# Products of zeros on TensorE in front of five layer norms' transposes and two short products of a perceiver block

### What does this kernel compute?

```python
x = x + cross_attention_8_heads(layernorm(x), ctx_1024)      # context 2 x 4096 x 256
x = x + window_and_latent_attention(layernorm(x))            # 16 heads, windows of 64
x = x + dense_moe(layernorm(x), gate_w, w1, b1, w2, b2)      # 8 experts, top 2, all computed
x = x + cross_attention_16_heads(layernorm(x), ctx_1024)
x = x + rwkv(layernorm(x))                                   # token mix, wkv scan, gate
x = x + chunked_moe(layernorm(x), Wr, W1, W2)                # tokens sorted by expert, 8 chunks

def _layernorm(x, axis=-1, eps=1e-05):
    m = jnp.mean(x, axis=axis, keepdims=True)
    v = jnp.var(x, axis=axis, keepdims=True)
    return (x - m) / jnp.sqrt(v + eps)
```

### Which lines change?

TensorE's program gets a helper that multiplies the zero tile with itself, repeated to 512 columns, into PSUM that nobody reads at that time. It is called with 18 products in front of the wait for `xn` in the layer norms of stages 2 to 6 (openings 1 to 5; `LN[0]` has none), and with 14 in front of each of two waits in the last stage. No other engine's program is changed.

```diff
+            def idle_products(dst, count):
+
+                for _ in range(count):
+                    mm(dst, zeros[:], bc(zeros[:], 1, 4), start=True, stop=True)
+
             def layer_norm(n):
                 ln = LN[n]
+                if n:
+                    idle_products(score[1][:, 512:1024], 18)
                 pe.wait_ge(ln["xn"], ln.n("xn", TT))
                 for f in range(2):
                     for t in range(TT):
@@ chunk_mixture
                 pe.wait_ge(cm["trc"], cm.n("trc", 1))
                 logits(cm, 5, gate_w)
 
+                idle_products(bank[1][:], 14)
                 pe.wait_ge(cm["c"], cm.n("c", 1))
                 pe.wait_ge(cm["iota"], cm.n("iota", 1))
 
                 mm(bank[3][:, 0:32], before, comb.rearrange("p t e -> p (t e)"), start=True, stop=True)
                 mm(bank[3][:, 32:64], ones[:], comb.rearrange("p t e -> p (t e)"), start=True, stop=True).then_inc(cm["c"], 1)
 
+                idle_products(bank[1][:], 14)
                 pe.wait_ge(cm["xl"], cm.n("xl", 1))
                 for t in range(TT):
                     pe.wait_ge(cm["pa"], cm.n("pa", t + 1))
```

### What did one profiled run look like?

The page is one execution under the profiler, slowest core; times in us unless marked ns, Lnnn a source line. Parts: engine busy times, 40 slices in busy tenths (PEclk is TensorE's granted clock), DMA queues, the critical chain, the costliest instruction groups (busy, mean ns, idle before and its releaser), DMA issues. The chain is left out here.

```text
span 1665.3 us, 25832 instructions
## 1 busy us (share of the span) xinstructions
PE 1492.9 (90%) x9887; PEld 1108.7 (67%) x9887; DVE 1042.8 (63%) x1604; ACT 738.7 (44%) x986; POOL 508.7 (31%) x640
## 2 busy tenths in 40 slices
PE   7979999999999979799998879998998999983498
PEld 5768787877877658699996645555664554441397
DVE  5865657666663457566666987777767775037631
ACT  4535555554444335434441115555554556841120
POOL 1003534353557630000003005444444445820000
PEclk9989999999999989699998989999999999986699
DMA  4432433333333100132232222111212200000272
GB/s 166 153 107 81 128 121 121 111 117 96 96 112 86 32 28 1 51 102 92 85 101 76 84 93 77 54 50 52 76 53 76 74 29 1 2 26 0 101 229 86
DMA packets 68767, 134.25 MB, mean 81 GB/s; under 512 B 8962, under 2 KB 39220, under 8 KB 68660
## 3 DMA queue, kind: packets, MB, share of 16 engines
q1 hardware_dynamic: 68468, 132.74, 24.4%
q10 hardware_dynamic: 192, 0.05, 0.0%
HBM read 98.64 MB, written 17.30 MB: 70 GB/s over the span
## 5 line engine op out<-in xcount | busy, mean ns | idle before, releaser
L887 ACT ACTIVATE P<-score 128x1024 f32<-128x1024 f32 x256 | 255.2, 1023 | 171.2 <-PE score L1359 171.2
L667 POOL CAST st<-ef 32x512 fp32r<-32x512 f32 x384 | 234.0, 609 | 315.2 <-PE score L1359 270.6
L2023 DVE TENSOR_REDUCE mx<-bank 128x1 f32<-128x512 f32 x384 | 247.3, 686 | 102.4 <-PE bank L1374 100.9
L1359 PE MATMUL score<-qs,st 97*128 97x512 f32 x512 | 174.2, 430 | 5.1 <-DMA qs<-shift 3.9
L1896 DVE TENSOR_REDUCE mx<-bank 128x1 f32<-128x512 f32 x192 | 123.6, 685 | 74.8 <-PE bank L1174 66.0
L626 POOL TENSOR_TENSOR sum<-sum,P 128x512 f32<-128x512 f32 x82 | 108.4, 1322 | 184.3 <-ACT P L801 184.3
L801 ACT ACTIVATE P<-score 128x1024 f32<-128x1024 f32 x128 | 129.4, 1024 | 69.2 <-PE score L1160 66.9
L1374 PE MATMUL bank<-ef,qm 128*128 128x512 f32 x384 | 142.1, 431 | 19.0 <-DVE mx L2023 14.2
L1124 PE MATMUL bank<-w_split,c_hi 128*128 128x256 f32 x768 | 147.3, 292 | 0.6 <-ACT v L897 0.6
L1390 PE MATMUL bank<-P,v 128*17 128x256 f32 x2048 | 137.0, 388 | 0.0
L1359 PEld LDWEIGHTS score<-qs,st 97*128 97x128 f32 x512 | 84.7, 191 | 74.5 <-ACT P L887 33.2
(11 more groups left out here) (358 smaller groups left out, 2652.2 us busy)
## 6 DMA issues: line engine op xcount, KB each, us to landing
c_hi<-split_ctx SPq DMA_DIRECT2D x48, 512.0 KB, 3.3
c_lo<-split_ctx SPq DMA_DIRECT2D x48, 512.0 KB, 4.8
w<-k SPq DMA_DIRECT2D x128, 128.0 KB, 3.6
arena<-in_L_ffn_W SPq DMA_DIRECT2D x16, 1024.0 KB, 5.4
c_in<-in_ctx SPq DMA_DIRECT2D x16, 512.0 KB, 3.9
split_ctx<-c_hi SPq DMA_DIRECT2D x16, 512.0 KB, 3.6
split_ctx<-c_lo SPq DMA_DIRECT2D x16, 512.0 KB, 4.8
w1raw<-in_L_ffn_w SPq DMA_DIRECT2D x8, 1024.0 KB, 4.9
```

Of the source, the lines that this page charges most:

```text
L667: pool.tensor_copy(st1[32 * block:32 * block + 32, k, :], ef1[rows, g % ERING, part, :].bitcast(F32)).then_inc(a[f"st{k}"], 16)
L887: act.activation(P1[:, index % PRING, :], score[n % 2][:], ACT.Exp).then_inc(a["p"], 1)
L1359: last = mm(score[n % 2][:, 512 * j:512 * j + 512], st1[0:97, pair, 128 * k:128 * k + 128], qs1[0:97, u % 2, 2 * pair:2 * pair + 2, :], st ...
L2023: v.tensor_reduce(mx1[:, u % 2, i, n:n + 1], bank_of(a, g + 1, f"m{n}")[:], AX.X, ALU.max).then_inc(a["red"], 1)
```

### How long did it take before?

| | us |
|---|---|
| median of 3 runs (lowest to highest) | 1664.59 (1664.46 to 1668.33) |
| the profiled execution's own time | 1667.36 |
| its span in the trace | 1665.3 |
| TensorE busy | 1492.9 (90%) |
| VectorE busy | 1042.8 (63%) |
| ScalarE busy | 738.7 (44%) |
| GpSimd busy | 508.7 (31%) |

### What was expected?

The prediction took slow TensorE work behind the five openings, at a lapsed clock, as what others wait for. Its savings came to about 14 us, taken as 11.5 for cover by other engines, giving 1653 us, range 1646 to 1660.

### Did it help?

Run time went down by 0.92%.

| | before | after |
|---|---|---|
| median of 5 runs, us | 1665.62 | 1653.05 |
| lowest to highest, us | 1664.46 to 1668.33 | 1650.90 to 1657.16 |
| span of the profiled execution, us | 1665.3 | 1652.3 |
| mean granted clock of TensorE | 0.948 | 0.963 |

The ratio of the times is 0.9908, with a 95% interval of 0.9886 to 0.9931: the kernel is faster by about 0.9%.

A forecast was written before the change was run, and what follows sets the result against it.

The forecast's parts named there:

- Length of the products: At openings 1, 3, 4 and 5, 18 products last some 4.1 us at full clock, inside the 5.97 us idle stretch.
- The strongest way to a slower kernel: At the five openings zero products don't raise the clock or it lapses first; time near 1680 us, chance of slower 0.05.
- The sum by opening: Savings at the five openings and in the last stage, about 14 us, taken as 11.5 for cover by other engines.
- Opening 1, forecast 3.4: Start of the second stage: transposes save 1.0 us, slow projections 2.4 (half of about 4.8), together 3.4.
- Opening 2, forecast 2.8: Start of the dense experts: transposes 1.0 us, logits 1.8, first expert about 1, less an overrun of 1: 2.8.
- Opening 3, forecast 2.5: Second cross attention: half of 8 us is 4, less an overrun of 0.5 and some cover by other engines: 2.5.
- Opening 4, forecast 1.9: Start of rwkv: transposes save 1.0 us, weight transposes about 0.9; the clock probably lapses again before the projections.
- Last stage, forecast 3.6: Opening 5: 1.0 + 1.8 us for transposes and logits; second group speeds the permuting products, 0.8; first group gains nothing.

### Why was the prediction right, and where its terms were off?

Forecast: 1653 us, range 1646 to 1660, which was 11.5 us of savings from a median of 1664.59 us. Measured: 1653.05, from 1665.62 over five runs. Opening 1 is below the layer norm that begins the second stage, and so on to opening 5 at the sixth and last.

**Main cause.** While VectorE and ScalarE form a layer norm, TensorE had nothing to do for up to 6 us, and its granted clock fell from 1.0 (2.4 GHz) to 0.5 (1.2 GHz), so that the transposes and what follows ran at half speed. Eighteen products of zeros in that stretch hold the clock or bring it back: at the first opening the ten microseconds behind the idle stretch went from a clock of 0.66 to 1.00. With the same number of products at the same places, but 16 columns wide in place of 512, the ratio to the kernel before was 0.9987 (0.9970 to 1.0004); with the wide products at the layer norms alone it was 0.9914 (0.9888 to 0.9941), as with everything (0.9908). It is the work in the gap that pays, and the layer norms' gaps are where it pays.

The Trainium skill (page "TensorE: Matmul & The Clock Gate", section "HAM oscillation — how this bites in real kernels") tells of the same pattern, a wait that re-throttles TensorE so that the next work starts cold. The trace of the kernel before agrees: at opening 4 the clock was 0.94 from 1485.4 to 1488.0 us and 0.50 from 1488.4 to 1491.0, and the transposes began at 1491.41. Windows of the kernel before:

```profile
1485.40:1488.00 2.60, 0.04 (x1) 0.00 (x0) 2.38 (x11) 0.00 (x0) 0.00 (x0) 0.94 0.35 91
1488.40:1491.00 2.60, 0.00 (x0) 0.00 (x0) 1.29 (x5) 1.23 (x2) 0.00 (x0) 0.50 0.87 260
```

**Length of the products.** I took 4.1 us for 18 at full clock, from permuting products 0.23 us apart. Measured: 4.06 us at openings 1, 4 and 5, and 4.05 at 3. At opening 2, which starts at half clock, I took 6 us with an overrun of about 1; it was 5.06 to 5.43 us in three traces, and in the full change the transposes started only 0.05 us after the last normalised tile, so nothing overran there. At opening 3, where the products start behind 12 transposes of weights, they held the transposes back by about 0.2 us, for 0.5 forecast. The strongest way to a slower kernel, that such products don't raise the clock, didn't happen: at opening 2 the clock was 0.50 at their start before and 0.80 over their stretch. The Trainium skill (page "TensorE: Matmul & The Clock Gate", section "Wait — 56ns, not 53.3ns?") has 426.7 ns at half and 215.7 ns at full clock between starts of 512-column matmuls. The trace agrees: at opening 2 the weight loads of the first products start 0.42 to 0.43 us apart, and at full clock 18 products last 4.06 us, of which the last one has 0.38, so the starts are 216 ns apart.

**The sum by opening** was right in mechanism and off in size. The terms came to 14 us, taken down to 11.5; the traces show 9.0 from the first opening on. This is one trace of each kernel. In the three traces without wide products at the layer norms that part took 1077.6 to 1081.1 us, in the three with them 1069.6 to 1072.1, so the gain is clear and its size is not known to a microsecond.

- Opening 1, forecast 3.4. The transposes gave 0.85 (1.94 to 1.09) and the projections 2.2 (9.29 to 7.10), so VectorE took up the first latent scores 3.13 us sooner after the statistics began (23.42 for 26.55). Only 1.49 was left at the stage's end. Among the attention units the clock lapses briefly in both traces, at different points (1.00 over 630 to 645 us before, 0.89 over the same part, 626.8 to 641.8, after), and in that part the lead shrank from 2.9 to 1.3 us. The term priced the start and did not ask what clock the rest of the stage would be given.
- Opening 2, forecast 2.8, measured 0.96. Here a step failed: the term took each faster piece as time off the stage. The transposes ended 0.95 us sooner, but VectorE, in its own order, was splitting weights for 2.28 us and copied the result no sooner. The logits went from 3.55 to 2.73 us and not to half, as the clock fell during them, so the first expert began slow again.
- Opening 3, forecast 2.5, measured 3.47: the projections all ran at full clock. This term varies: without wide products the stage took between 599.2 and 602.6 us in three traces, as the clock lapses before or behind the transposes; with them 598.0 to 599.1. The means are 2.8 us apart, near the 2.5 of the forecast; the 3.47 are in part chance.
- Opening 4, forecast 1.9, measured 1.40. The transposes of the layer norm and of the weights were done 2.1 us sooner, near the forecast. The clock did lapse again before the projections, as forecast (0.70 over the idle 3.8 us, then 0.50). The projections for the scan ended 2.76 us sooner, and 1.34 of it were given back where the last 16 products of the stage, behind 34 us in which TensorE waits for VectorE, took 6.48 us for 5.14. How much of this stage's last step is the change's isn't shown: in the other traces it took 5.13 to 6.13 us.
- Last stage, forecast 3.6, measured 1.69. Transposes 0.85; logits 0.83 and not 1.8, as the clock was 0.68 over them. The first group of 14 zero products, placed before the two short products that count tokens, was priced at nothing. It began as the clock fell, took 5.72 us in a gap of about 4, held the two short products back for 1.40 us and VectorE for 0.83. The second group did hand a full clock to the permuting products, but VectorE sets their pace: from its last tile of the permutation to ScalarE's first copy of the permuted tokens it took 0.82 us for 1.46 before, a gain of 0.6, forecast 0.8. The two groups without any products at the layer norms gave a ratio of 0.9986 (0.9968 to 1.0004). With the layer norms' products, the kernel took 1653.64 us without the first group and 1655.48 without either, a difference that the few runs can't tell from none.

**Luck in the total.** Between the two profiled executions another 4.0 us came from the first cross attention, before any product runs. In the six traces of this study that piece took 580.2 to 593.2 us with no order by what the kernel holds later, so I don't count it as the change's. Over five runs each the medians differ by 12.6 us, of which the traces place 9.0. The same gap came back in the two other variants with wide products at the layer norms: without both groups of the last stage the median was 14.0 us below that of the kernel before beside them (1669.49), of which the traces place 9.8, and without the first group alone 15.9, of which they place 11.4. In the two variants without wide products at the layer norms little is missing: 3.8 us below, of which the traces place 3.5, with the narrow products, and 2.3, of which they place 1.5, with the last stage's groups alone. So where the change has its wide products at the layer norms, some 4 us are placed by no trace behind the first opening. Scatter would fit, and so would a first piece that the change shortens in most executions, though one of its three traces has 587.7 us there; which it is stays open. The forecast hit the median nearly to the microsecond with terms that were partly too large; that is chance.

### What carries over to other kernels?

Where TensorE waits some microseconds for another engine and has dense or many small instructions to do behind the wait, cheap products into unused PSUM that fit into the wait can keep its clock, as they did through the transposes of all five openings here; price them at the clock that is granted when they begin, because an overrun lands on the critical path. Put them where the work behind the wait is itself TensorE-bound, and look first at what the next engine in the chain is doing: at one opening here it was busy and the gain was lost. Where the engine behind them sets the pace, as in the last stage here, they bring little.

### What did the runs show of the hardware?

- The clock outlives the end of a dense stream by some microseconds, and by how many differs from one execution to the next. In the idle stretch of opening 3 it was 0.79 before, and 1.00 in the kernel that has only the last stage's groups, whose work up to there is the same; the fall can come before the transposes or behind them. Windows of the kernel before, and of that with the last stage's groups alone:

```profile
885.00:888.40 3.40, 0.00 (x0) 0.00 (x0) 3.18 (x12) 0.91 (x3) 1.47 (x2) 0.79 0.70 282
```

```profile
894.30:897.70 3.40, 0.00 (x0) 0.00 (x0) 3.18 (x12) 0.91 (x3) 1.47 (x2) 1.00 0.70 276
```

- At opening 4 of the kernel before, 24 transposes ran at 0.50 to 0.51 until about 1498 us, and then the clock was 1.00: it rose behind the work that could have used it. The Trainium skill (page "TensorE: Matmul & The Clock Gate", section "Part 4: PE-mode transpose") says that the full clock doesn't engage for transposes. The trace doesn't agree, since only transposes had run in the 7 us before that rise; two more traces without wide products at the layer norms show the rise at the same place. Windows of the kernel before:

```profile
1491.00:1498.00 7.00, 5.71 (x24) 4.64 (x24) 3.02 (x5) 3.37 (x4) 0.00 (x0) 0.50 0.06 1
1498.00:1500.00 2.00, 0.11 (x1) 0.00 (x0) 1.83 (x6) 0.00 (x0) 0.00 (x0) 1.00 0.00 0
```

- Logits products of 8 columns kept TensorE busy for 2.58 of 2.6 us while the clock fell under them. Windows of the kernel after:

```profile
1551.90:1554.50 2.60, 2.58 (x16) 2.58 (x17) 0.00 (x0) 1.41 (x2) 0.00 (x0) 0.68 1.01 397
1554.50:1560.00 5.50, 5.50 (x15) 2.07 (x16) 4.55 (x28) 0.20 (x1) 0.00 (x0) 0.53 0.53 170
```

A busy share near 1 in the profile is thus no promise of a full clock.
